# Graph network, layer 2: a third tile of every sixth ring made by one-hot matmuls, and the last ring's third pick placed ahead of its tiles

**Profiler page.** The page is one execution under the profiler, slowest core; times in us unless marked ns, Lnnn a source line. Parts: engine busy times, 40 slices in busy tenths (PEclk is TensorE's granted clock), DMA queues, the critical chain, the costliest instruction groups (busy, mean ns, idle before and its releaser), DMA issues.

```text
span 724.9 us, 20596 instructions
## 1 busy us (share of the span) xinstructions
PE 610.2 (84%) x5045; PEld 490.8 (68%) x5045; DVE 578.5 (80%) x1863; ACT 269.2 (37%) x626; POOL 505.7 (70%) x582
## 2 busy tenths in 40 slices
PE   2259999999996179998999999889899899999872
PEld 1239999999994156776777777667677667777752
DVE  8999999999958987778877877677777678777556
ACT  1657777777725741221122221122112111221114
POOL 2047777777787477777777777777777777777753
PEclk9559999999998579999999999999999999999985
DMA  6052222222220332222222232232222222222213
GB/s 171 3 178 72 79 76 77 79 77 76 80 54 0 90 81 67 72 70 70 69 72 70 68 77 73 58 76 77 68 70 68 71 68 71 69 71 67 69 28 89
DMA packets 37682, 52.98 MB, mean 73 GB/s; under 512 B 10565, under 2 KB 25558, under 8 KB 37606
## 3 DMA queue, kind: packets, MB, share of 16 engines
q0 software_dynamic: 17504, 35.88, 19.7%
q1 hardware_dynamic: 16352, 13.88, 6.2%
q10 hardware_dynamic: 3750, 2.44, 1.4%
HBM read 46.56 MB, written 5.60 MB: 72 GB/s over the span
## 4 chain that ended last, share of the span: by engine, by line
POOL 48%; DVE 24%; issue 21%; DVEq 2%; PE 2%; DMA 2%; ACT 1%; POOLq 1%; SPq 0%; ACTq 0%
POOL keys_room L631 23%; POOL G_odd L631 22%; DVE keys_room L1266 7%; DVE oh_src L1265 4%; POOL late L537 3%; DVE sum L1287 2%; DVE Y L1287 2%; DVE stats L1410 1%; DVEq L1287 1%; PE misc L1129 1%; DMA G_odd<-x_dram,idx 1%; DVE Y L1421 1%; DVE Y L1532 1%; DVE Xparts L1325 0%; DVE Xs L1316 0%
## 5 line engine op out<-in xcount | busy, mean ns | idle before, releaser
L1017 PE MATMUL misc<-Xparts,sum 128*128 128x384 bf16 x1300 | 232.3, 331 | 12.6 <-DVE keys_room L1437 12.6
L631 POOL DMA_INDIRECT keys_room<-x_dram,idx x178 | 170.4, 957 | 57.9 <-issue 57.6
L631 POOL DMA_INDIRECT G_odd<-x_dram,idx x177 | 167.0, 944 | 54.0 <-issue 54.0
L1428 DVE TENSOR_TENSOR sum<-misc,node_id 128x3200 bf16<-128x3200 f32 x53 | 184.6, 3483 | 10.4 <-PE misc L1005 9.8
L1017 PEld LDWEIGHTS misc<-Xparts,sum 128*128 128x128 bf16 x1300 | 128.5, 101 | 90.6 <-DVE keys_room L1437 16.2
L814 ACT COPY late<-ring_ps 128x384 f32<-128x384 f32 x104 | 49.7, 478 | 283.1 <-PE ring_ps L1064 268.5
L910 PE MATMUL z_ps<-room,Xparts 128*128 128x216 bf16 x1200 | 151.5, 258 | 1.5 <-DVE Y L1287 1.5
L537 POOL DMA_INDIRECT late<-xs_dram,idx x128 | 122.3, 956 | 40.0 <-issue 37.9
L729 ACT CAST room<-ring_ps 128x300 bf16<-128x300 f32 x288 | 114.1, 411 | 36.2 <-PE ring_ps L901 25.6
L910 PEld LDWEIGHTS z_ps<-room,Xparts 128*128 128x128 bf16 x1200 | 112.5, 98 | 11.6 <-DVE Y L1287 2.8
L1491 DVE TENSOR_TENSOR late<-late,z_ps 128x12 f32 x416 | 69.6, 167 | 52.2 <-DVE late L1491 1.2
(11 more groups left out here) (196 smaller groups left out, 545.3 us busy)
## 6 DMA issues: line engine op xcount, KB each, us to landing
G_rows<-x_dram SPq DMA_DIRECT2D x544, 0.5 KB
G_rows<-x_dram ACTq DMA_DIRECT2D x480, 0.5 KB
types<-in_edge_type_dram SPq DMA_DIRECT2D x28, 192.0 KB
keys_room<-x_dram,idx POOLq DMA_INDIRECT x178
G_odd<-x_dram,idx POOLq DMA_INDIRECT x177
late<-xs_dram,idx POOLq DMA_INDIRECT x128
types<-in_edge_type_dram SPq DMA_DIRECT2D x27, 64.0 KB
x_dram<-Xs SPq DMA_DIRECT2D x6, 256.0 KB
```

The source lines that it names most:

```text
L631: g.indirect_dma_start(rows[:, q, :], None, x1_dram[:, :], bass.IndirectOffsetOnAxis(ap=idx[:, 2 * odd + b, j:j + 1], axis=0)).then_inc(la ...
L1017: last = t.matmul(misc[0][:, 0:3 * D], oh_pick[:, n, h, :], Xparts[:, h, :, :].rearrange("p c f -> p (c f)"), start=(h == 0), stop=(h == H ...
L1428: v.tensor_tensor(oh_pick[:, n, :, :], misc[1][:, n * P:(n + 1) * P].unsqueeze(1).to_broadcast([P, HB, P]), node_id[:, :].unsqueeze(2).to_ ...
```

**Timings so far.**

| | us |
|---|---|
| median of 3 runs | 727.58 (726.79 to 728.32) |
| the profiled execution, its own time | 726.76 |
| its span in the profile | 724.9 |
| PE (TensorE) busy in the span | 610.2 (84%) |
| DVE (VectorE) busy | 578.5 (80%) |
| POOL (GpSimd) busy | 505.7 (70%) |
| ACT (ScalarE) busy | 269.2 (37%) |
| gathers of layer 2 into `G` (in `keys_room`) | 170.4 (x178) |
| gathers of layer 2 into `G_odd` | 167.0 (x177) |

**Computes.**

```python
hsrc = h[src]
coef = w_comp[etype]
for b in range(8):
    msg = msg + hsrc @ weight[b] * coef[:, b][:, None]
msg = msg * norm
node_repr = relu(segment_sum(msg, dst) + bias_param)
x = layernorm(x + node_repr)
```

**Change tried.** In the fourth ring of each six, four in all, tile 13 is no longer gathered. `sources` spreads its source numbers while the ring before runs, VectorE makes its one-hots (`one_hot_of_extra`) in a memory of their own, `oh_extra`, TensorE picks it after the ring before has gone through the bases (`extra_pick`), and VectorE puts the rows into `G_odd` (`extra_out`) before it adds the ring before. The last ring's third pick goes the same way: its one-hots are made before the second set of coefficients, its matmuls stand before the ring's first tiles and no longer behind them, and its rows come out before ring 24 is added. The loop of VectorE is unrolled to six rings a turn, the lists of source numbers take four more rows, and two buffers of rows are now tiles of `G_odd` that no gather writes.

```diff
+    EXTRA_AT = 4
+    EXTRAS = GANGS // 2 + 1
...
+        G_extra = G_odd[:, PICKS[0], :]
+        oh_extra = sb("oh_extra", [P, HB, P], BF16)
+        G_rows = [sb("G_rows0", [P, D], F32), G_odd[:, PICKS[1], :]]
...
-                        if q in PICKS or q == left_out:
+                        if q in PICKS or q in left_out:
                             continue
...
-                                    ROW_TILE if u % GANG == GANG - 1 else RING)
-                gather_ring(w, RINGS - 1, 1, EXTRA)
+                                    (ROW_TILE,) if u % GANG == GANG - 1 else (EXTRA,) if u + 1 == EXTRA_AT else ())
+                gather_ring(w, RINGS - 1, 1, (EXTRA,))
...
-                    t.matmul(misc[1][:, 2 * P:3 * P], unit[:, RINGS + 1:RINGS + 2].to_broadcast([P, P]),
+                    t.matmul(misc[1][:, 2 * P:3 * P], unit[:, bass.ds(RINGS + 1 + extra[0], 1)].to_broadcast([P, P]),
...
+            def extra_pick(w, e, ring):
+
+                pe.wait_ge(s_ohextra, w * EXTRAS + (e + 1))
+                pe.wait_ge(s_picked, (w * RINGS + ring) * 2 + 3)
+                for h in range(HB):
+                    last = t.matmul(misc[0][:, 0:3 * D], oh_extra[:, h, :],
+                                    Xparts[:, h, :, :].rearrange("p c f -> p (c f)"),
+                                    start=(h == 0), stop=(h == HB - 1))
+                last.then_inc(s_extra, 1)
...
+                        elif j == EXTRA and extra:
+                            pe.wait_ge(s_extraout, w * EXTRAS + (extra[0] + 1))
+                            source = G_extra
...
+                        if q == 0 and extra:
+                            pe.wait_ge(s_extraout, w * EXTRAS + (extra[0] + 1))
                         pick(w, i + 1, q // 2, q % 2)
...
                         through_bases(w, i, i, whole, 0)
+                        if m == EXTRA_AT - 1:
+                            extra_pick(w, two, i + 1)
...
+                extra_pick(w, EXTRAS - 1, RINGS - 1)
                 tiles_of(w, RINGS - 1, 1, RINGS // 2 - 1, first)
-                pe.wait_ge(s_ohextra, w + 1)
-                for h in range(HB):
-                    last = t.matmul(misc[0][:, 0:3 * D], oh_pick[:, 1, h, :],
-                                    Xparts[:, h, :, :].rearrange("p c f -> p (c f)"),
-                                    start=(h == 0), stop=(h == HB - 1))
-                last.then_inc(s_extra, 1)
                 through_bases(w, RINGS - 1, RINGS - 1, first, 0)
-                tiles_of(w, RINGS - 1, 1, RINGS // 2 - 1, second, plain=PLAIN // 2 - 1, last_ring=True)
+                tiles_of(w, RINGS - 1, 1, RINGS // 2 - 1, second, plain=PLAIN // 2 - 1, extra=(EXTRAS - 1,))
...
+            def one_hot_of_extra(w, i):
+
+                dve.wait_ge(s_srcs, w * RINGS + i + 2)
+                v.tensor_tensor(oh_extra[:, :, :],
+                                misc[1][:, 2 * P:3 * P].unsqueeze(1).to_broadcast([P, HB, P]),
+                                node_id[:, :].unsqueeze(2).to_broadcast([P, HB, P]),
+                                ALU.is_equal).then_inc(s_ohextra, 1)
+
+            def extra_out(w, e):
+
+                dve.wait_ge(s_extra, w * EXTRAS + (e + 1))
+                v.tensor_reduce(G_extra, misc[0][:, 0:3 * D].rearrange("p (c f) -> p f c", c=3),
+                                AX_X, ALU.add).then_inc(s_extraout, 1)
...
+                with dve.Fori(0, GANGS // 2) as two:
+                    for m in range(1, 2 * GANG + 1):
+                        i = two * (2 * GANG) + (m - 1)
+                        coefficients(w, i + 1, 0)
+                        picked_out(w, i + 1, 0)
+                        one_hot_of_sources(w, i + 2, 0)
+                        if m == EXTRA_AT:
+                            one_hot_of_extra(w, i + 1)
+                        coefficients(w, i + 1, 1)
+                        picked_out(w, i + 1, 1)
+                        one_hot_of_sources(w, i + 2, 1)
+                        weigh(w, i + 2)
+                        if m == EXTRA_AT:
+                            extra_out(w, two)
+                        add_tiles(w, i, i, range(RING), 0)
+                coefficients(w, RINGS - 1, 0)
+                picked_out(w, RINGS - 1, 0)
+                one_hot_of_extra(w, RINGS - 1)
+                coefficients(w, RINGS - 1, 1)
+                picked_out(w, RINGS - 1, 1)
+                extra_out(w, EXTRAS - 1)
                 add_tiles(w, RINGS - 2, RINGS - 2, range(RING), 0)
```

More of the change, by code:

```diff
@@ L93, in gnn_kernel @@
     assert ACT_CHUNKS == (NQ + 1) * GANG and GANGS % 4 == 0
+    EXTRAS = GANGS // 2 + 1
+    assert EXTRA_AT % 2 == 0 and EXTRA_AT % GANG == 1
     assert HALF < EXTRA < PICKS[1] and EXTRA != ROW_TILE
@@ L185, in gnn_kernel @@
         G, at = inside(keys_room, 0, F32, RING, D)
-        picks_i = sb("picks_i", [RINGS + 2, 2, P], I32)
-        picks_hl = sb("picks_hl", [RINGS + 2, 2, 2, P], I32)
+        picks_i = sb("picks_i", [RINGS + 1 + EXTRAS, 2, P], I32)
+        picks_hl = sb("picks_hl", [RINGS + 1 + EXTRAS, 2, 2, P], I32)
         picks = sb("picks", [P, 2, 2, P], BF16)
@@ L190, in gnn_kernel @@
         G_odd = sb("G_odd", [P, RING, D], F32)
-        G_rows = [sb(f"G_rows{i}", [P, D], F32) for i in range(2)]
+        G_extra = G_odd[:, PICKS[0], :]
+        oh_extra = sb("oh_extra", [P, HB, P], BF16)
+        G_rows = [sb("G_rows0", [P, D], F32), G_odd[:, PICKS[1], :]]
         unit = sb("unit", [P, P], BF16)
@@ L413, in _ @@
                 e0 = ((RINGS - 1) * RING + EXTRA) * P
-                sp.dma_start(picks_i[RINGS + 1:RINGS + 2, n, :], src[e0:e0 + P].rearrange("(r x) -> r x", r=1)
+                sp.dma_start(picks_i[RINGS + EXTRAS:RINGS + EXTRAS + 1, n, :], src[e0:e0 + P].rearrange("(r x) -> r x", r=1)
                              ).then_inc(s_lpick, 16)
+                e0 = (EXTRA_AT * RING + EXTRA) * P
+                far = 2 * GANG * stride
+                last = e0 + (EXTRAS - 2) * far
+                sp.dma_start(picks_i[RINGS + 1:RINGS + EXTRAS - 1, n, :],
+                             src[e0:last].rearrange("(r x) -> r x", x=far)[:, 0:P]).then_inc(s_lpick, 16)
+                sp.dma_start(picks_i[RINGS + EXTRAS - 1:RINGS + EXTRAS, n, :],
+                             src[last:last + P].rearrange("(r x) -> r x", r=1)).then_inc(s_lpick, 16)
             e0 = (GANG * RING + ROW_TILE) * P
@@ L636, in _ @@
             with pool.Fori(0, n_pass) as w:
-                gather_ring(w, 0, 0, RING)
+                gather_ring(w, 0, 0, ())
                 with pool.Fori(0, GANGS // 2) as two:
@@ L768, in picks_as_numbers @@
                 a.copy(unit[:, :], ident[:, :])
-                a.copy(picks[0:RINGS + 2, :, :, :], picks_hl[:, :, :, :]).then_inc(s_picks, 1)
+                a.copy(picks[0:RINGS + 1 + EXTRAS, :, :, :], picks_hl[:, :, :, :]).then_inc(s_picks, 1)
             def normalise(layer, to, made):
@@ L996, in _, with sources @@
             pe.sem_inc(s_S, 2)
-            def sources(i, oh_done, extra=False):
+            def sources(i, oh_done, extra=()):
                 pe.wait_ge(s_ohpick, oh_done)
                 for part in range(2) if extra else ():
-                    t.matmul(misc[1][:, 2 * P:3 * P], unit[:, RINGS + 1:RINGS + 2].to_broadcast([P, P]),
+                    t.matmul(misc[1][:, 2 * P:3 * P], unit[:, bass.ds(RINGS + 1 + extra[0], 1)].to_broadcast([P, P]),
                              picks[:, part, 0, :], start=(part == 0), stop=(part == 1))
@@ L1035, in coefs, with tiles_of @@
                 last.then_inc(s_cmm, 1)
-            def tiles_of(w, i, odd, nth, quads, beside=False, plain=None, gang=None, buf=0, before_last=False,
-                         last_ring=False):
+            def extra_pick(w, e, ring):
[6 more added lines that the diff above has]
+                last.then_inc(s_extra, 1)
+            def tiles_of(w, i, odd, nth, quads, beside=False, plain=None, gang=None, buf=0, next_extra=(), extra=(),
+                         unpicked=0):
                 rows, landed = (G_odd, s_g_odd) if odd else (G, s_g)
@@ L1049, in tiles_of @@
                             pe.wait_ge(s_picked, (w * RINGS + i) * 2 + (PICKS.index(j) + 2))
-                        elif j == EXTRA and last_ring:
-                            pe.wait_ge(s_extraout, w + 1)
-                            source = G[:, j, :]
+                        elif j == EXTRA and extra:
+                            pe.wait_ge(s_extraout, w * EXTRAS + (extra[0] + 1))
+                            source = G_extra
+                        elif j == EXTRA and odd:
+                            pe.wait_ge(landed[j], (w * (RINGS // 2 - 1) + nth) * 16 + 16)
                         elif j == EXTRA:
-                            pe.wait_ge(landed[j], (w * (RINGS // 2 - odd) + nth) * 16 + 16)
+                            pe.wait_ge(landed[j], (w * (RINGS // 2 - EXTRAS + 1) + unpicked) * 16 + 16)
                         elif j != ROW_TILE:
@@ L1068, in tiles_of @@
```

(15 more changed lines are left out.)

**Effect.** New time over old: 1.0447, so slower.

The changed kernel took 758.52 us (median of 6 runs, 758.10 to 759.51), the kernel before beside it 727.18 us: a ratio of 1.0447, 95% interval 1.043 to 1.0464, 31 us slower. The profiled execution took 758.65 us with a span of 756.7 us.

The account below looks back on a forecast made before the run. The prediction took GpSimd's row gathers in layer 2 as the bound: 727.6 - 5.0 (four gathers dropped) - 1.3 (last ring's pick moved) + 3.0 (lag left at the end) = 724.3 us, range 720.9 to 728.6.

Parts of the forecast that it names:

- That GpSimd's gathers set the pace: Layer 2: row gathers of 1.25 us each bound the kernel; taking out 4 saves 5.0 us.
- a ring ahead: Layer 2, after each extra pick: GpSimd is a ring ahead of the other engines and doesn't stall.
- That TensorE runs 5 to 6 us later and wins this back at 1 us a ring: After each extra pick: lag regained at about 1 us a ring; about 3 us left after the last such pick.
- this size: Extra pick of 25 matmuls in each stretch: 2.12 + 2.28 = 4.4 us added on TensorE.
- this hold: Coefficients wait behind the new one-hot of 3.48 us; with the pick, TensorE runs some 5 to 6 us later.
- The end: Last ring's pick, 5.74 us on the chain, moved ahead of the first tiles: 1.3 us credited.
- the dependence: Last ring: the pick moved ahead of the tiles also delays VectorE's adds, which the bases wait for.
- The rival that it named: TensorE and VectorE, waiting on each other's picks, become the pace; each stretch loses 2 us more, near 730 us; slower 0.15.
- It fits, but thinly: Each stretch shrinks from 102.5 to 101.25 us while TensorE's work grows from about 93 to 98 us.

**Why the prediction was wrong.**

The prediction was 724.3 us, faster by 0.5%; the kernel took 758.5 us, 4.5% slower. In what follows a stretch is six rings, the extra pick stands behind the bases of its ring 3, and a ring's time is the distance from its bases to those of the ring before.

**That GpSimd's gathers set the pace: right for the kernel before, no longer for the changed one.** A stretch has 82 gathers of 1.25 us, 102.5 us, and dropping one saves 1.25 us. But TensorE and VectorE, which wait for each other's picks, one-hots, coefficients and adds, have a pace of their own. In the kernel before they took 16.3 us a ring, 97.8 us a stretch, where the rows had already landed. They stood 4.7 us behind the gathers' limit, not the 9 us that TensorE's idle share suggests. The change took 1.25 us from the side with the limit and laid some 11 us on the other.

**The main cause.** With the four picks the exchange of TensorE and VectorE takes 109.2 us for six rings, against 101.25 us of gathers, and becomes the pace: TensorE's waits for landing rows fell from 23.7 to 0.5 us, its waits for VectorE's reduced picks rose from 12.6 to 33.1 us, and GpSimd, which the prediction had "a ring ahead" and never held, had to wait 16.2 us for buffers. With the four picks alone undone, and all else as changed, the kernel took 729.8 us, 1.0048 times the kernel before, in place of 1.0447: 29 us hang on them.

**That TensorE runs 5 to 6 us later and wins this back at 1 us a ring: the step that failed.** The rate was about right: with VectorE's loop of six rings, rings that nothing held took 15.7 to 16.1 us, about 95 us a stretch against the gathers' 101.25, 1 us a ring less. But that is some 6 us in a stretch, and the lag that the change made was 14 us in each stretch with a loop stop (9 in the last), not 5 to 6. In the profiled execution it consists of:

- The pick's own matmuls on TensorE, 4.2 us. Cut from 25 matmuls to one, with all waits kept (24 of 25 blocks of nodes left out), they gave back 17 us over four stretches. The prediction had this size.
- The one-hot of 3.5 us ahead of coefficients that TensorE waits for, 2.6 us of idle each time. The prediction named this hold; with the pick it makes 6.9 us. Moved one place down VectorE's queue it gave back 13 us: 745.8 us.
- A stop of VectorE of 3.3 to 3.6 us wherever its loop of six rings jumps back, three times in all, which the prediction left out. Written out, without jumps, the changed kernel took 738.4 us beside 724.9, a ratio of 1.0188: 19 us back, of which the three rings at the jumps make 15.
- TensorE's clock behind these waits, which the prediction left out too. Behind the 2.6 us of idle the 16 matmuls of the bases took 4.5 us in place of 2.85 in all four stretches, and behind the 4.1 to 4.3 us of idle that each loop stop made, a pick's first 12 matmuls took 3.6 to 3.7 us in place of 2.1: 1.7 and 1.5 us, some 11 us over the kernel.

The two rings around the extra pick took 18.7 and 22.0 us and the ring at the jump 20.7, in place of about 15.8 each: 14 us in such a stretch.

**The loop is a cost only together with the picks.** In the kernel before, the same unrolling moved nothing (ratio 1.0014, 0.9995 to 1.0033): there it trades a 0.61 us stop in each ring for one long stop in six, and the gathers' limit covers both. Once the pair of engines sets the pace, each jump shows in full, 20.7 us for that ring in place of 15.7: 3.5 us of stop and 1.5 us of slower matmuls behind it. The gains of the three single repairs, 17, 13 and 19 us (the pick cut to one matmul, the one-hot made later, the loop written out), are 49 us against a loss of 31, so they can't simply be added. They share the clock's part: 6.8 us of the 13 and 5.4 us of the 19 are the same matmuls of the bases running at the full clock. That the gathers' limit returns once enough is repaired would explain the rest, but this is argued and not shown, as no run combines two repairs.

What the stop itself is, was not isolated. The Trainium skill ("Runtime: NRT & Kernel Launch", Instruction fetch mechanics) says that a jump to a place outside the window of loaded pages waits for a transfer, and by that the stop would be code fetched again. The runs agree so far: the stop went with the jump, and the instruction queue's packets, 57 before and 74 in the changed kernel, fell to 67. No run varied the length of the loop to find where it begins.

**The end: predicted 1.3 us gained, measured 2.6 us lost.** The last ring's pick left the place between its first tiles and the bases, where it cost 5.7 us of the chain. But its reduction now stands ahead of the adds of ring 24, which those bases wait for. VectorE waited 6.0 us for the pick, added for 4.6 us, and TensorE stood for 4.75 us. The prediction saw the dependence and priced it too low. Two kernels that differ mainly in this took 729.8 and 727.1 us.

**The rival that it named was the outcome, but at a quarter of its size.** By that rival the pace becomes TensorE's and VectorE's, and each stretch loses 2 us more, near 730 us: the stretches together grew by 30.3 us, 7.6 each. It got a chance of 0.15, while "It fits, but thinly" was argued from busy sums (98 of 101 us) and not from the pair's pace, which the rings early in layer 2, at 16.3 us with rows already there, showed in the trace.

**What stays open.** With the tiles of ring 3 added ahead of the extra pick's reduction the changed kernel took 755.9 us, only 3 us less, though VectorE had idled 4.75 us there. TensorE was the late one, and as the bases ran at the full clock in two of that run's four stretches, 3.4 us less, it isn't shown that the order gained anything. Without jumps ring 4 was 0.7 to 2 us shorter; there the clock accounts for 1.7 us in three stretches and 0.4 us in the other. Why the clock fell behind some of these equal waits and not behind others stays open.

**What to carry to other kernels.**

When one engine sets the pace and two others hand work back and forth, find the pace of that pair from stretches where it wasn't held up, and compare it with the limit; busy shares overstate the room. Work moved from the limit to the pair is free only up to that difference (here 4.7 us in six rings), and its place in the partner's queue can cost nearly as much as its length (13 us back for one place, 17 us for the matmuls). A loop stop that is hidden today becomes time as soon as its engine joins the limit. When a variant comes out better, look whether it removed the work or only met a higher clock: the same 16 matmuls took 2.85 or 4.5 us behind the same wait.

**What the runs showed of the hardware.**

VectorE stopped 3.3 to 3.6 us at each jump back of a loop of six rings in the changed kernel (3.1 to 3.5 us in its variants with the same loop), and 0.61 us at one of one ring; with the loop written out, nothing at that place. TensorE's granted clock was lower right behind some of its waits. Windows of the changed kernel around the extra pick and around the jump (window, length, busy us and instructions of PE, PEld, DVE, ACT and POOL, granted clock, DMA share, GB/s):

```profile
325.00:332.00 7.00, 4.78 (x33) 3.08 (x30) 7.00 (x3) 1.30 (x3) 5.17 (x7) 1.00 0.19 51
332.00:338.00 6.00, 5.59 (x34) 5.21 (x35) 4.62 (x5) 0.72 (x1) 4.58 (x5) 0.72 0.34 99
338.00:342.00 4.00, 4.00 (x29) 2.77 (x27) 0.56 (x1) 0.00 (x0) 2.98 (x4) 1.00 0.18 52
...
380.00:386.00 6.00, 1.81 (x10) 0.85 (x10) 2.76 (x3) 1.05 (x3) 4.48 (x6) 0.86 0.22 56
386.00:392.00 6.00, 6.00 (x46) 4.16 (x45) 3.61 (x4) 0.72 (x3) 4.48 (x6) 0.86 0.20 55
```

Right behind the wait of 2.63 us the granted clock was 0.72 for 6 us, a mix of the full 2.4 GHz and the lower level of 1.2 GHz, and the bases' 16 matmuls took 4.54 us. With the loop written out the same wait was followed by a clock of 1.00 at the same place, and they took 2.86 us:

```profile
332.00:338.00 6.00, 5.28 (x42) 4.33 (x43) 4.93 (x5) 0.72 (x1) 4.48 (x6) 1.00 0.37 99
...
332.72 0.46 PE L1045 MATMUL z_ps<-wparts,oh_type 128*128 128x32 bf16 x12 [2.63 <-DVE room L1501]
...
333.04 2.86 PE L1104 MATMUL z_ps<-late,W 128*128 128x192 f32 x16
```

The wait was the same 2.63 us each time, and in the profiled executions the slow matmuls stood behind four of four such waits in the changed kernel, two of four with the adds moved ahead of the reduction, one of four with the loop written out and three of four with the extra pick cut to one matmul. With the extra one-hot made later there was no such wait, and the bases took 2.85 us in all four stretches. So a wait of this length may cost another 1.7 us in the matmuls behind it, and need not: what decides it these runs don't show.
